# Rotary embedding: neighbouring rows swapped by DMA instead of a second projection with rotated weights

## The edit

The second projection and `wrot` are gone. ScalarE copies the one projection from PSUM to an SBUF tile `flat` and issues two DMAs from its own queue, which write `flat`'s odd partitions to the even ones of `swap` and the reverse. VectorE multiplies `flat` by cos, waits for the swap, multiplies `swap` by a sine table whose even rows were negated once at the start, and adds. Both tiles have two buffers. TensorE and ScalarE handle tile m of turn t + 2 in quarter m of turn t (eight tiles before the loop instead of seven); VectorE's order is as before, so it turns a tile one quarter after its copy.

```diff
 # TensorE
-                    for rot in range(2 if a == 0 else 1):
-                        q = 8 * t + 2 * m + rot if a == 0 else 8 * NITS + 4 * t + m
-                        w = wrot if rot else wa[a]
-                        pe.wait_ge(qk_out, q + 1)
-                        for h in range(2):
-                            last = pe.matmul(ps[0:96, (2 * m + rot if a == 0 else m) % 2, 0:NTOK * BI], w[...], ...)
-                        last.then_inc(qk_mm, 1)
+                    q = 4 * (t + NITS * a) + m
+                    pe.wait_ge(qk_out, q + 1)
+                    for h in range(2):
+                        last = pe.matmul(ps[0:96, m % 2, 0:NTOK * BI], wa[a][:, h, 96 * m:96 * m + 96], ...)
+                    last.then_inc(qk_mm, 1)
...
-                        if sub == 0 and not final:
+                        if a == 0 and not (final or static_last(t)):
+                            qk(t + 2, sub)
+                        elif a == 1 and sub == 0 and not final:
                             qk(t + 1, 3)
...
 # ScalarE, qk_copy(t, u, m), called after the exponential of each quarter
+                    if a == 0:
+                        if not (isinstance(q, int) and q < 2):
+                            act.wait_ge(qk_ready, q - 1)
+                        act.activation(flat[m % 2][:], ps[0:96, m % 2, 0:NTOK * BI].rearrange(...),
+                                       ACT.Identity).then_inc(qk_out, 1)
+                        act.wait_ge(qk_out, q + 1 + 2)
+                        for side in range(2):
+                            act.dma_start(swap[m % 2][side:96:2], flat[m % 2][1 - side:96:2]).then_inc(swapped[m % 2], 16)
...
 # VectorE, rotate(t, u, m)
-                    for rot in range(2):
-                        dve.wait_ge(qk_mm, 8 * t + 2 * m + rot + 1)
-                        dve.tensor_tensor(rope[m % 2][:, rot], ps[0:96, rot, 0:NTOK * BI].rearrange("p (s i) -> p s i", i=BI),
-                                          bc((sin if rot else cos)[:], 2, BI), ALU.mult).then_inc(qk_out, 1)
-                    dve.wait_ge(qk_out, 8 * t + 2 * m + 2 + 2)
+                    dve.wait_ge(qk_out, 4 * t + m + 1 + 2)
+                    dve.tensor_tensor(rope[m % 2][:, 0], flat[m % 2][:], bc(cos[:], 2, BI), ALU.mult).then_inc(rope_steps, 1)
+                    dve.wait_ge(swapped[m % 2], 32 * (2 * t + m // 2 + 1))
+                    dve.tensor_tensor(rope[m % 2][:, 1], swap[m % 2][:], bc(sin[:], 2, BI), ALU.mult).then_inc(rope_steps, 1)
+                    dve.wait_ge(rope_steps, 2 * (4 * t + m + 1))
                     dve.tensor_tensor(qkT[u][:, m], rope[m % 2][:, 0], rope[m % 2][:, 1], ALU.add
                                       ).then_inc(qk_ready, 1)
```

More of the change, by code:

```diff
@@ L196, in vit_tower @@
         wa = [sb(f"wa{a}", [128, 2, 3 * E], to=tok) for a in range(2)]
-        wrot = sb("wrot", [128, 2, 2 * E], to=tok)
+        sign = sb("sign", [96, 1], to=tok)
         wp0 = [sb(f"wp0_{a}", [128, E], to=tok) for a in range(2)]
@@ L228, in vit_tower @@
         rope = [sb(f"rope{u}", [96, 2, NTOK, BI], to=att) for u in range(2)]
+        flat = [sb(f"flat{u}", [96, NTOK, BI], to=att) for u in range(2)]
+        swap = [sb(f"swap{u}", [96, NTOK, BI], to=att) for u in range(2)]
         NT = sb("NT", [128, 2, NTOK, NIMG], to=att)
@@ L371, in vit_tower @@
         qk_ready = sem("qk_ready")
+        swapped = [sem(f"swapped{u}") for u in range(2)]
+        rope_steps = sem("rope_steps")
         kbd_ready = sem("kbd_ready")
@@ L723, in _ @@
             conv0(0, 1, 1)
-            pe.wait_ge(w_built, 2)
+            pe.wait_ge(w_built, 4)
             for k in range(2):
@@ L788, in qk @@
                 def qk(t, m):
-                    for rot in range(2 if a == 0 else 1):
-                        q = 8 * t + 2 * m + rot if a == 0 else 8 * NITS + 4 * t + m
-                        w = wrot if rot else wa[a]
-                        pe.wait_ge(qk_out, q + 1)
-                        for h in range(2):
[L795 to L798, removed]
-                        last.then_inc(qk_mm, 1)
+                    q = 4 * (t + NITS * a) + m
+                    pe.wait_ge(qk_out, q + 1)
+                    for h in range(2):
+                        last = pe.matmul(ps[0:96, m % 2, 0:NTOK * BI], wa[a][:, h, 96 * m:96 * m + 96],
+                                         NT[:, h, :, bass.ds(t * BI, BI)], start=(h == 0), stop=(h == 1))
+                    last.then_inc(qk_mm, 1)
                 def scores(t, u, sub):
@@ L854, in turn @@
                             scores(t + 1, 1 - u, sub - 2)
-                        if sub == 0 and not final:
+                        if a == 0 and not (final or static_last(t)):
+                            qk(t + 2, sub)
+                        elif a == 1 and sub == 0 and not final:
                             qk(t + 1, 3)
-                        elif sub > 0 and not (final or static_last(t)):
+                        elif a == 1 and sub > 0 and not (final or static_last(t)):
                             qk(t + 2, sub - 1)
@@ L863, in attention @@
                 values()
-                for m in range(7):
+                for m in range(7 if a else 8):
                     qk(m // 4, m % 4)
@@ L1076, in qk_copy @@
                 def qk_copy(t, u, m):
[L1078 to L1082, removed]
+                    q = 4 * (t + NITS * a) + m
+                    act.wait_ge(qk_mm, q + 1)
+                    if a == 0:
+                        if not (isinstance(q, int) and q < 2):
+                            act.wait_ge(qk_ready, q - 1)
+                        act.activation(flat[m % 2][:], ps[0:96, m % 2, 0:NTOK * BI].rearrange("p (s i) -> p s i", i=BI),
+                                       ACT.Identity).then_inc(qk_out, 1)
+                        act.wait_ge(qk_out, q + 1 + 2)
+                        for side in range(2):
+                            act.dma_start(swap[m % 2][side:96:2], flat[m % 2][1 - side:96:2]).then_inc(swapped[m % 2], 16)
+                    else:
+                        act.wait_ge(s_mm, 4 * (t + NITS * a) - 4 + 2)
+                        act.activation(qkT[u][:, m], ps[0:96, m % 2, 0:NTOK * BI], ACT.Identity).then_inc(qk_out, 1)
+                        act.wait_ge(qk_out, q + 1 + 2)
+                        act.sem_inc(qk_ready, 1)
                 def exps(t, sub):
@@ L1119, in turn @@
                             exps(t + (sub + 2) // 4, (sub + 2) % 4)
-                        if a == 1 and sub == 0 and not final:
+                        if a == 0 and not (final or static_last(t)):
+                            qk_copy(t + 2, u, sub)
+                        elif a == 1 and sub == 0 and not final:
                             qk_copy(t + 1, 1 - u, 3)
@@ L1135, in attention @@
                 values_out()
-                if a == 1:
-                    for m in range(7):
-                        qk_copy(m // 4, m // 4, m % 4)
+                for m in range(7 if a else 8):
+                    qk_copy(m // 4, m // 4, m % 4)
                 exps(0, 0)
@@ L1231, in _ @@
                 dve.tensor_tensor(w3[:, dy, :], w3[:, dy, :], s3row[:], ALU.mult)
[L1232 to L1236, removed]
+            dve.tensor_reduce(sign[:], ident[0:96, 0:96].rearrange("p (n e) -> p e n", e=2)[:, 0, :], AX_X, ALU.add).then_inc(w_built, 1)
+            dve.wait_ge(w_built, 2)
+            dve.tensor_scalar(sign[:], sign[:], -2.0, 1.0, ALU.mult, ALU.add).then_inc(w_built, 1)
+            dve.wait_ge(w_built, 3)
+            last = dve.tensor_scalar(sin[:], sin[:], sign[:], None, ALU.mult)
             last.then_inc(w_built, 1)
-            dve.wait_ge(w_built, 2)
+            dve.wait_ge(w_built, 4)
             dve.sem_inc(pw_done, 6)
```

## The program it belongs to

```python
def rotate_half(x):                      # x: (..., 16), neighbouring elements are a pair
    x_even, x_odd = x[..., ::2], x[..., 1::2]
    return stack((-x_odd, x_even), axis=-1).reshape(x.shape)

qkv = norm(h) @ W_attn + b_attn
q, k, v = split(qkv)
q = q * cos + rotate_half(q) * sin       # cos, sin: (26, 16), each angle stands twice
k = k * cos + rotate_half(k) * sin
att = softmax(q @ k.T / 4 + causal) @ v
```

## The kernel as it stood

| what | value |
|---|---|
| median of three runs | 1769.46 us (1762.23 to 1774.85) |
| the profiled execution | 1776.83 us, span 1775.0 us |
| TensorE, whole span | 1414.4 us busy, 80% |
| VectorE | 1350.5 us, 76% |
| ScalarE | 974.0 us, 55% |
| GpSimd | 674.6 us, 38% |
| first attention block, projection of queries and keys to last key block | about 908 to 1085 us of the span |
| second attention block, same part | about 1165 to 1312 us |

### One profiled run, no edit

The page is one execution under the profiler, slowest core; times in us unless marked ns, Lnnn a source line. Parts: engine busy times, 40 slices in busy tenths (PEclk is TensorE's granted clock), DMA queues, the critical chain, the costliest instruction groups (busy, mean ns, idle before and its releaser), DMA issues.

```text
span 1775.0 us, 33744 instructions
## 1 busy us (share of the span) xinstructions
PE 1414.4 (80%) x11529; PEld 877.8 (49%) x11529; DVE 1350.5 (76%) x1738; ACT 974.0 (55%) x2013; POOL 674.6 (38%) x1031
## 2 busy tenths in 40 slices
PE   3778878897878888785699998489988119999995
PEld 1333433343333334342565557455578107888884
DVE  2999998999989998992738885737746407888884
ACT  1578776777677777783125554247642015555551
POOL 0232322232223223322328883059950742333333
PEclk9888988798888988896699996699966559999998
DMA  3343443344334433432052330044305332333333
GB/s 114 91 114 103 117 109 94 103 113 112 105 94 115 110 104 101 119 73 48 3 116 49 68 58 1 9 112 83 72 15 216 102 127 45 56 56 57 57 58 83
DMA packets 132436, 149.98 MB, mean 84 GB/s; under 512 B 19991, under 2 KB 117089, under 8 KB 132129
## 3 DMA queue, kind: packets, MB, share of 16 engines
q1 hardware_dynamic: 107777, 115.02, 24.2%
q0 software_dynamic: 24544, 33.41, 10.5%
HBM read 83.85 MB, written 23.66 MB: 61 GB/s over the span
## 4 chain that ended last, share of the span: by engine, by line
PE 40%; DVE 33%; POOL 11%; issue 8%; ACT 3%; DMA 2%; SPq 2%; POOLq 0%; DVEq 0%; ACTq 0%
DVE acc L1259 30%; POOL kbd L585 7%; PE ps L795 6%; PE ps L922 5%; PE ps L942 4%; PE ps L650 3%; POOL sorted_x L602 3%; PE ps L926 3%; PE ps L841 2%; PE ps L820 2%; PE ps L943 2%; PE ps L705 2%; PE ps L808 1%; PE ps L882 1%; PE ps L753 1%
## 5 line engine op out<-in xcount | busy, mean ns | idle before, releaser
L1259 DVE SCALAR_TENSOR_TENSOR acc<-g,wdw,acc 128x1936 f32<-128x1936 f32 (+1 forms) x320 | 741.6, 2326 | 38.4 <-ACT acc L973 28.4
L431 POOL DMA_DIRECT2D patches<-g x392 | 217.5, 589 | 607.7 <-ACT g L996 586.8
L585 POOL TENSOR_TENSOR kbd<-qkT,headmask 96x156 f32<-96x156 f32 x512 | 282.5, 588 | 146.7 <-ACTq L1082 87.9
L650 PE MATMUL ps<-xin,w 45*64 45x384 f32 x2880 | 256.1, 508 | 37.7 <-DMA xin<-in_windows_dram 29.8
L669 PE MATMUL ps<-acc,wpw 64*64 64x384 f32 x960 | 139.9, 653 | 130.7 <-ACT acc L981 111.9
L650 PEld LDWEIGHTS ps<-xin,w 45*64 45x64 f32 x2880 | 124.7, 139 | 162.7 <-issue 88.8
L968 ACT ACTIVATE g<-ps,sb 128x768 f32<-128x768 f32 x120 | 119.0, 992 | 124.0 <-PE ps L650 123.7
L617 POOL DMA_INDIRECT sums<-yt,dest x66 | 104.7, 1587 | 209.7 <-DVE yt L1466 176.8
L996 ACT ACTIVATE g<-ps,bpw 128x192 f32<-128x192 f32 x480 | 155.0, 442 | 16.1 <-PE ps L674 15.2
L687 PE MATMUL ps<-patches,w 96*64 96x432 f32 (+1 forms) x608 | 137.5, 523 | 15.1 <-DMA patches<-g 8.6
L669 PEld LDWEIGHTS ps<-acc,wpw 64*64 64x64 f32 x960 | 48.5, 180 | 204.1 <-issue 198.7
(11 more groups left out here) (146 smaller groups left out, 2193.0 us busy)
## 6 DMA issues: line engine op xcount, KB each, us to landing
xin<-in_windows_dram SPq DMA_DIRECT2D x160, 236.2 KB
patches<-g SPq DMA_DIRECT2D x392, 54.0 KB
patches<-g POOLq DMA_DIRECT2D x392, 54.0 KB, 3.0
vrep<-all_values SPq DMA_DIRECT2D x64, 312.0 KB
W<-in_W_dram SPq DMA_DIRECT2D x16, 576.0 KB, 11.5
xt<-sorted_x SPq DMA_DIRECT2D x33, 194.0 KB, 2.6
all_values<-XS SPq DMA_DIRECT2D x26, 192.0 KB, 2.0
b2e<-in_L_ffn_b_dram SPq DMA_DIRECT2D x33, 96.0 KB, 2.8
```

Source lines behind the costliest of these rows:

```text
L431: eng.dma_start(patches[k % 2][:, h, r, :], g3[k % 2][row0:row0 + C1, r // RH2, :, :]).then_inc((q_loaded if h else p_loaded)[k % 2], 16)
L585: last = pool.tensor_tensor(kbd[sub % 2][:, h, j, :].rearrange("p (g k) -> p g k", g=6), bc(qkT[u][:, 2 + h, :, 4 * sub + j], 1, 6), bc(he ...
L650: last = pe.matmul(rowsof(64 * h, 64, 4 * j + 2 * side, 2), w0[rows, dx, :], xin[k % 2][rows, h, 2 * j:2 * j + 2, dx * BI:dx * BI + ROW], ...
L1259: ins = dve.scalar_tensor_tensor(o, src, w, o, ALU.mult, ALU.add)
```

## Expected

TensorE was taken to set the pace, with VectorE and GpSimd close behind. Pace (-10 to +6 us), late swaps (0 to +12) and the start (0 to +6) summed to about +7 us: 1776 us, range 1756 to 1803 us.

## Timing with the edit

Slower: a run takes 1.5% more time than it did.

| | before | after |
|---|---|---|
| median | 1768.9 us (4 runs, 1762.23 to 1774.85) | 1799.24 us (4 runs, 1788.0 to 1804.15) |
| ratio | | 1.0154, 95% interval 1.0106 to 1.0202: +27 us (19 to 36) |
| span of the profiled execution | 1775.0 us | 1797.6 us |

The change made the kernel 1.5% slower. The predicted range, 1756 to 1803 us, holds the 1799 us near its upper end; "within 1%", called the likeliest class, did not come.

A forecast was written before the change was run, and what follows sets the result against it.

The forecast's parts named there:

- within 1%: Whole kernel: time changes by no more than 1% either way, chance 0.60; slower by over 1% had 0.33, faster 0.07.
- TensorE sets the pace, and its saving can't pay out: First attention block, steady part: TensorE never idle, 5.24 us per quarter; removing 1.56 us can't pay fully, VectorE and GpSimd close.
- Both products at the price of the add, 0.785 us, so 5.25 us per quarter: Steady loop: VectorE's products from SBUF give 5.05 us plus 0.2 us gaps per quarter; -10 to +6 us over 30.
- slow a little: Steady loop: GpSimd's key blocks, at 607 ns against 542 ns in the second block, should slow somewhat; no separate size given.
- Slack is 1 to 2 us, the vrep loads can delay the swap now and then, 0 to +12 us: Loop: swap lands 2 to 3 us after issue; vrep loads, 36% of DMA time, can delay it, 0 to +12 us.
- Ahead of the loop each pair of tiles takes some 6 us, 0 to +6 us: Before the loop: seven tiles through two buffers, some 6 us per pair against 2.8 us per tile before; 0 to +6 us.
- three terms: Steady pace -10 to +6 us, swap delayed by vrep loads 0 to +12 us, tiles ahead of the loop 0 to +6 us.

## Review

### Why the prediction held in its range and missed in its class

The main cause of the loss is that the swap by DMA comes late, because it flies at the same time as the loads of the replicated values (four DMAs of 312 KB at once, one turn's worth). The swap took 2.1 us in the median and up to 8.6 us behind such a burst. With the transfers left out (the neighbours then stay unswapped), and nothing else changed, the kernel took 1771.97 us, a ratio of 1.0014 to the one before (0.9977 to 1.0052), against 1.0154 (1.0106 to 1.0202) with them. With the loads inside the loop cut to a twenty-sixth, every swap issued from 940 to 1075 us landed within 2.3 us and VectorE waited for none there. That kernel took 1790.04 us (1.0108, an interval that overlaps the changed kernel's), so the part of the burst is read from the traces. Ahead of the loop the loads were never cut in a run; there the cause is read from the flights alone: 7.3 to 8.6 us while the loads moved, 2.0 to 2.5 us after them.

**"TensorE sets the pace, and its saving can't pay out": right.** The old kernel with one projection only, which keeps both products on PSUM and leaves out the swap, ran most quarters at 4.69 us instead of 5.24 and took 1751.5 us (0.9902). So 1% was there to be had if nothing were paid for it. Next in line stood VectorE and GpSimd together, at 4.65 and 4.61 us of work by the prediction's rows: they were busy 23.0 and 23.3 of 24 us.

**"Both products at the price of the add, 0.785 us, so 5.25 us per quarter": right in kind, too small in size.** Beside a busy GpSimd the products from SBUF took 0.90 to 0.91 us each, and a quarter that waits for no swap 5.4 us. With the cos product put back on PSUM it took 0.577 us and the quarter 5.04 us. GpSimd's key blocks, which the prediction let "slow a little" at no price, went from 607 to 689 ns in the run without transfers. With each projection made twice as well, so that the clock stayed at 1.00, VectorE and GpSimd were both busy 32.9 of 34 us, and no run tells which of them holds the quarter at 5.4 us. With swap transfers gone and the clock held up by a projection made twice, the way from the first of the 32 softmax steps to the last took 163.2 us against 156.2 us before, so this term is about +7 us over the loop in the traces, above its bound of +6.

**"Slack is 1 to 2 us, the vrep loads can delay the swap now and then, 0 to +12 us": the mechanism was named, the size came from a mean.** The prediction read 0.36 as the loads' share of the DMA time; the row gives how busy the 16 DMA engines were on average over 115 us. The loads come in bursts: while one late swap flew, from 949.6 to 957.9 us, the DMA engines were busy 0.87 of the time. The delay came once in every turn whose loads the loop issues, with waits of 2.8 to 3.7 us in five of the six, 17 us in all. Steps after a wait ran faster (4.2 us instead of 5.4, and the products took 0.58 us there while GpSimd stood idle), which gave part of it back. By the pairs of runs with and without transfers, this costs the loop 8.5 us, or 15.4 us where TensorE makes the projection twice in both.

**"Ahead of the loop each pair of tiles takes some 6 us, 0 to +6 us": the step that failed most, by the length of the flight.** The prediction let a swap land in 2 to 3 us there, and counted seven tiles where the changed kernel has eight. The first swaps meet eight vrep loads, and with two buffers the next copy waits until the tile two before it is turned. The first four sin products came at 902.11, 907.72, 913.16 and 917.42 us: a pair took 9.7 to 11 us, most of it one flight of 7.3 to 8.6 us. After the loads had landed, the next pair took 4.5 us. The start of the block, up to its first softmax step, took 32.1 us instead of 21.2, and only 16.9 us without the transfers.

**The granted clock was missing from the sum.** Before, TensorE was busy all the time in the loop, at 1.00. With its second projection gone it had gaps. In the run without transfers it waited up to 2.2 us in a quarter for key blocks and was busy 14.9 of 20 us at a mean of 0.88; in the stretch that followed it ran at 0.50, the lower of its two levels (1.2 GHz), for 27 us, and was the limit again at 6.94 us per quarter. The changed kernel had such quarters too (0.61 in the stretch 965 to 991 us). Making each projection twice, without the transfers, held 1.00 from 933 to 1048 us and took 6 us off the attention block (220.5 to 214.4 us), 5.3 of them in the loop; the two kernels' timed ratios, 1.0014 and 0.9975, have intervals that overlap. With the swap kept, the same edit raised the clock but changed nothing in the time (ratio 1.0146 against 1.0154); why is not shown. The Trainium skill, "TensorE: Matmul & The Clock Gate", section "HAM oscillation — how this bites in real kernels", describes a kernel whose waits for a DMA leave TensorE idle and its clock lowered each time. The trace agrees for this pair, where TensorE with gaps fell to the lower level and without them did not, 0.53 against 1.00 in the stretch 961 to 995 us; but the waits here were for key blocks and not for a DMA. Nor do gaps always bring it: the old kernel with one projection was busy 16 to 17 of every 19 to 20 us from 948 to 1025 us, at 0.92 to 0.96.

The middles of the forecast's three terms were -2 us for the pace, +6 us for late swaps and +3 us for the start, +7 us in all. In the traces of the first attention block, up to the next normalised X, the start cost 10.9 us and the loop 20.8 us (7.0 for the pace, 5.3 for the clock, 8.5 for late swaps), and what follows them 4.3 us, which no term had: 36 us together, each read from one trace. The upper bounds of the three terms add up to +24 us, or 1793 us. The 1799 us lie above that, and inside the range only because its end stood 10 us further out, without a term: that the range held is in part luck.

One thing stays open. The block grew by 36 us in the traces, the kernel by 27 us (19 to 36) in the timed runs, and the same holds for each of the seven variants measured: the block's difference to the kernel before is 3 to 10 us more than that of the median times. With the projection made twice and no transfers the block is 4 us longer than before, and the kernel 4 us shorter by its ratio (0.9937 to 1.0013). There is one trace of the kernel before, of an execution 8 us above its median, and how much its block varies from run to run was not measured. So the +7 us for the pace, which is a distance to that trace, could be several us less.

### What to carry to other kernels

A small DMA on the critical path has the flight time of the worst moment, not its median: look at what else is in flight when it is issued (here 1.2 MB once per turn), and give it a lookahead of that length or place the bulk load elsewhere (no run here tried either). A mean DMA share over a long stretch hides the burst: read it over the flight itself. When work is taken off the busiest engine, price the next engines with their operands where they will then lie, and check that TensorE's clock survives the gaps. A prologue with two buffers pays one full flight for each pair of tiles, so size that flight by what else moves at the time.

### What the runs showed of the hardware

- A VectorE product of two SBUF operands (96 x 416, float32) took 0.90 to 0.91 us while GpSimd worked and 0.58 us while it stood idle; the same product from PSUM took 0.577 us beside a busy GpSimd. The Trainium skill, "GPSIMD Engine Reference", section "Specifications", has the two engines share their SBUF interfaces, with contention for VectorE instructions of two SBUF inputs; the trace agrees, with 0.91 against 0.577 us. GpSimd's own products (96 x 156) took 689 ns instead of 607 in the run without transfers, where both of VectorE's products of a quarter read SBUF.
- A DMA from ScalarE's queue (q10 in the profile) took 8.29 us instead of 2.1 behind loads from SyncE's queue (q1). The DMA engines were busy 0.87 of that flight, though the mean of the 24 us around it was only 0.39.
- In the run without transfers TensorE was busy for 34.0 of 34.0 us at a granted clock of 0.53 and did 237 matmuls. In the next 26 us it was busy for 21.7 us at 0.87 and did 238. A full busy share alone doesn't tell how much work gets done.
